# Rows of B and C of a batch 2 KB apart in DRAM, in a tensor allocated first

**Profile.** The page is one execution under the profiler, slowest core; times in us unless marked ns, Lnnn a source line. Parts: engine busy times, 40 slices in busy tenths (PEclk is TensorE's granted clock), DMA queues, the critical chain, the costliest instruction groups (busy, mean ns, idle before and its releaser), DMA issues.

```text
span 1521.7 us, 24707 instructions
## 1 busy us (share of the span) xinstructions
PE 1087.4 (71%) x5712; PEld 650.5 (43%) x5713; DVE 924.3 (61%) x1589; ACT 628.6 (41%) x1131; POOL 686.6 (45%) x561
## 2 busy tenths in 40 slices
PE   3676778877877777786787777874642069999990
PEld 1232444544544444543543444542532046666650
DVE  5995475476576577556657567557676623333436
ACT  4564444444444444443544444452445712222210
POOL 0004675676676676565677566570002811111110
PEclk9686988898898998898999988897765579999995
DMA  9805998889999979999979999995324422222218
GB/s 343 280 3 105 186 162 181 184 160 198 186 177 167 184 171 183 186 174 164 186 175 184 184 177 156 190 142 207 144 101 149 159 91 84 86 85 84 83 55 338
DMA packets 139640, 245.56 MB, mean 161 GB/s; under 512 B 15536, under 2 KB 40624, under 8 KB 139616
## 3 DMA queue, kind: packets, MB, share of 16 engines
q1 hardware_dynamic: 131632, 222.46, 68.9%
q0 software_dynamic: 5680, 18.65, 3.3%
q10 hardware_dynamic: 2304, 4.20, 0.7%
HBM read 203.49 MB, written 41.75 MB: 161 GB/s over the span
## 4 chain that ended last, share of the span: by engine, by line
DMA 28%; PE 23%; SPq 22%; issue 12%; DVE 9%; ACT 3%; POOL 1%; DVEq 0%; ACTq 0%; POOLq 0%
DMA q_parts<-parts 10%; SPq L403 9%; SPq L400 8%; DMA Cs<-bc_rows 6%; DMA k_parts<-parts_b 6%; PE bank L1231 5%; PE bank L1213 5%; PE bank L1214 5%; DMA Bs<-bc_rows 4%; SPq L426 4%; DMA o_r<-pair_y 1%; PE bank L1201 1%; PE bank L951 1%; DVE h L1387 1%; PE bank L1157 1%
## 5 line engine op out<-in xcount | busy, mean ns | idle before, releaser
L568 POOL TENSOR_TENSOR hC<-h,Cs 128x512 f32<-128x512 f32 x256 | 329.4, 1287 | 234.0 <-DMA Cs<-bc_rows 126.9
L761 ACT ACTIVATE bank<-delta,negA 128x512 f32 (+1 forms) x256 | 176.9, 691 | 461.5 <-DVE h L1387 459.8
L1013 PE MATMUL bank<-hC,identF 128*128 128x512 f32 x512 | 315.2, 701 | 39.9 <-ACT uy L749 35.8
L1387 DVE TENSOR_TENSOR_SCAN h<-bank,dBu 128x512 f32<-128x512 f32 x256 | 307.3, 1211 | 1.1 <-POOL dBu L561 1.1
L1369 DVE TENSOR_TENSOR dBu<-bank,Bs 128x512 f32<-128x512 f32 x128 | 87.9, 687 | 256.0 <-DMA Bs<-bc_rows 232.7
L561 POOL TENSOR_TENSOR dBu<-du,Bs 128x512 f32<-128x512 f32 x128 | 162.4, 1269 | 78.8 <-DMA Bs<-bc_rows 66.0
L1056 PEld LDWEIGHTS bank<-vf,pT 128*128 128x128 f32 x1280 | 190.1, 212 | 11.6 <-issue 9.7
L1056 PE MATMUL bank<-vf,pT 128*128 128x33 f32 x1280 | 184.2, 281 | 0.0
L1406 DVE TENSOR_REDUCE mx<-bank 128x1 f32<-128x128 f32 (+3 forms) x256 | 113.4, 481 | 49.1 <-PE bank L1030 48.6
L1213 PE MATMUL bank<-wg,e_xT 128*128 x468 | 141.5, 315 | 0.0
L1214 PE MATMUL bank<-wu,e_xT 128*128 x468 | 141.4, 315 | 0.0
(11 more groups left out here) (226 smaller groups left out, 1759.1 us busy)
## 6 DMA issues: line engine op xcount, KB each, us to landing
Bs<-bc_rows SPq DMA_DIRECT2D x256, 256.0 KB, 10.4
Cs<-bc_rows SPq DMA_DIRECT2D x256, 256.0 KB, 10.6
slots_x<-zeros SPq DMA_DIRECT2D x1, 10023.0 KB, 38.4
e_x<-slots_x SPq DMA_DIRECT2D x39, 257.0 KB, 3.3
q_st<-q_parts SPq DMA_DIRECT2D x64, 128.0 KB, 6.5
k_st<-k_parts SPq DMA_DIRECT2D x64, 128.0 KB, 5.1
o_r<-pair_y SPq DMA_DIRECT2D x16, 512.0 KB, 10.0
wg<-in_wg_t SPq DMA_DIRECT2D x8, 704.0 KB, 9.8
```

Source lines behind the costliest of these rows:

```text
L568: nc.gpsimd.tensor_tensor(hC[:, n % NHC], h[:, n % NH], Cs[n % NCC][:], ALU.mult).then_inc(hC_done, 1)
L761: nc.scalar.activation(ps_dA[(n + 2) % NDA][:], delta[:, nx % 2], ACT.Exp, scale=negA[:, nx % NG, (n + 2) % NST:(n + 2) % NST + 1]).then_i ...
L1013: mm(ps_y[:], identF[:], hC[:, n % NHC], start=n == 0, stop=n == NST - 1, skip_group_check=True).then_inc(y_acc, 1)
L1387: v.tensor_tensor_scan(h[:, n % NH], ps_dA[n % NDA][:], dBu[:, n % NDB], 0.0, ALU.mult, ALU.add).then_inc(scan_done, 1)
```

**Old kernel.**

- time, median of 3 (lowest, highest): 1522.05 us (1515.4, 1522.69)
- profiled execution: time, span: 1523.52 us, 1521.7 us
- busy: TensorE, VectorE, GpSimd, ScalarE: 1087.4, 924.3, 686.6, 628.6 us
- DMA traffic, mean rate: 245.56 MB, 161 GB/s
- loads of B and of C: 256 each, 256 KB each
- main loop, about: 130 to 1010 us

**Computes.**

```
x_dbl = einsum('ke,bel->bkl', x_proj_w, u)      # u: 512 channels
Bm, Cm = x_dbl[:, DR:DR+16], x_dbl[:, DR+16:]   # (batch, 16, 512 steps)
...
def step(state, xs):                            # over the 512 steps
    d_t, B_t, C_t, u_t = xs
    dA = exp(d_t[..., None] * A)
    state = state * dA + (d_t * u_t)[..., None] * B_t[:, None, :]
    y_t = einsum('ben,bn->be', state, C_t)
```

**Change tried.** The tensor of rows is laid out as (batch, row, step) in place of (row, batch and step), and is allocated ahead of the other three internal DRAM tensors, not third of four. The rows of one batch, 8 KB apart before, are 2 KB apart, and the 32 rows of a batch are one stretch of 64 KB. Sizes, the number and order of the DMAs, and their semaphores stay.

```diff
+        bc_rows = nc.dram_tensor("bc_rows", (NB, NBC, S), F32, kind="Internal").ap()
         slots_x = nc.dram_tensor("slots_x", (TILES * P, EW), F32, kind="Internal").ap()
         q_parts, k_parts = (nc.dram_tensor(n, (P, 2, S), F16, kind="Internal").ap() for n in ("q_parts", "k_parts"))
-        bc_rows = nc.dram_tensor("bc_rows", (NBC, TOK), F32, kind="Internal").ap()
         pair_y = nc.dram_tensor("pair_y", (2 * TOK + P, E), F32, kind="Internal").ap()
...
             def load_B(n, b):
-                sp.dma_start(Bs[n % NBB][:], bc_rows[n:n + 1, bass.ds(b * S, S)].broadcast_to([P, S])).then_inc(d_B[n % NBB], 16)
+                sp.dma_start(Bs[n % NBB][:], bc_rows[b, n:n + 1].broadcast_to([P, S])).then_inc(d_B[n % NBB], 16)
 
             def load_C(n, b):
-                sp.dma_start(Cs[n % NCC][:], bc_rows[NST + n:NST + n + 1, bass.ds(b * S, S)].broadcast_to([P, S])).then_inc(d_C[n % NCC], 16)
+                sp.dma_start(Cs[n % NCC][:], bc_rows[b, NST + n:NST + n + 1].broadcast_to([P, S])).then_inc(d_C[n % NCC], 16)
 
             for b in range(NB):
                 sp.wait_ge(f_xdev, b + 2)
-                sp.dma_start(bc_rows[:, b * S:(b + 1) * S], xd[0:NBC, b * S:(b + 1) * S]).then_inc(d_rows[b > 0], 16)
+                sp.dma_start(bc_rows[b], xd[0:NBC, b * S:(b + 1) * S]).then_inc(d_rows[b > 0], 16)
```

**Effect.** Run time went down by 9.0%.

The kernel after takes 1387.45 us (median of 4 runs, 1385.98 to 1388.75), before 1522.37 us (median of 4, 1515.4 to 1530.24). The ratio is 0.9097, with a 95% interval of 0.9067 to 0.9127: 9% faster. The profiled execution after took 1385.98 us with a span of 1384.0 us.

What follows compares the result with a forecast made beforehand. The prediction took the DMA engines to bound the kernel from 130 to 1010 us. Taking about 23 us, a tenth of VectorE's 232.7 us wait for B, off 1522 us gave 1499, rounded to 1500 us, range 1430 to 1545 us.

Steps and rivals of the forecast that it cites:

- What limits the kernel before: Main loop, 130 to 1010 us: the place read, not the number of bytes, sets the rate, about 175 GB/s against 345.
- first reading: From 130 to 1010 us the DMA engines bind the kernel, being 0.83 to 1.03 busy in every stretch.
- That rows 8 KB apart act as one: Loads of B and C: if memory serves places 8 KB apart from one part, loads 2 KB apart overlap better; no size.
- How much of it is won: VectorE's wait for rows of B: a tenth of 232.7 us goes, about 23 us, as engines take loads in order.
- The argument against a gain: Batches' rows start 4 KB apart yet B lands in 10.1 and 10.4 us; time stays 1522 us; within 0.5%: chance 0.29.
- Slower because neighbours collide: Landing of loads grows from 10.4 to about 10.7 us, 26 us more, 1548 us; slower by over 0.5%: chance 0.23.

**Why the prediction was wrong in its size.**

**The cause.** The gain comes from the distance between the rows that successive loads read. With rows 2 KB apart in the tensor's old place the kernel took 1388.14 us, as with the whole change (1387.45 us); with the tensor moved ahead but the rows still 8 KB apart it took 1469.99 us, where the kernel before took 1503.1 us. Each load of a row of B or C reads the same 2 KB of DRAM 128 times, once for each partition: 512 loads of 256 KB are about 134 of the 203.49 MB that the page before counts as read. When all loads of a batch were made to read one single row (the other rows left out of the computation), a load landed in 10.5 us and the kernel took 1522.3 us. The kernel before, with 32 different rows 8 KB apart, was hardly better (10.4 us to landing, 1510.31 us on that chip). When loads alternated between just two rows 2 KB apart, they landed in 4.0 us and the kernel took 1389.95 us. So the loads of one row came only so fast, rows 8 KB apart in the old place shared that limit as if they were one, and neighbours did not.

**What limits the kernel before: right in its conclusion, not in its first reading.** The prediction held that the place read, not the number of bytes, sets the rate of the main loop. With the same bytes, packets and destinations the rate from 250 to 310 us was 173 GB/s before and 175 GB/s with the single row, but 217 GB/s with rows 2 KB apart in the old place and 214 GB/s with two of them in turn: only the places read differ. Its opening, that the DMA engines bind the loop because they are 0.83 to 1.03 busy, does not carry that. With the single row 1 KB further in, the main loop had the rate of the unshifted one (178 and 177 GB/s) at a busy share of 0.80 and not 0.98.

**That rows 8 KB apart act as one: right, as far as it goes.** The prediction named it as a condition, and the runs bear it out for this tensor as it lay. It is no rule: with all rows 1 KB further in and still 8 KB apart the kernel took 1389.79 us, and with the tensor made longer but no row moved 1505.83 us.

**How much of it is won: the step that failed.** The prediction took the DMA engines' fixed order of loads as a reason for little overlap, and put the gain at a tenth of the 232.7 us that VectorE waited for rows of B, 23 us. That tenth had no row behind it. Of the wait 0.6 us were left: 232.1 us went. Two rows in turn were enough for that: loads go out as B and C in turn, with more than one in flight, and once they read places that do not share the limit, DMA holds 3% of the chain that ended last, with no load of B or C among its main lines. An estimate shows how little was needed. A step of the loop loads 512 KB of B and C; 256 steps took 891.6 us before, about 150 GB/s, and 754.4 us after, about 178 GB/s. The loop now asks for about a fifth more than the rows gave before, and they give it.

**Where the rest went: not asked.** The prediction did not ask what would bound the loop then. VectorE's wait for ScalarE's copy of du into PSUM, made once a turn (L809), grew from 22.8 to 87.8 us, and the scan's wait for GpSimd's dBu from 1.1 to 39.4 us, 103.3 us in all. So 232.1 - 103.3 = 128.8 us remained, with 7.2 us less of VectorE's own busy time 136.0 us; the stretch of its products with B became 137.2 us shorter, where 23 us were forecast. The whole wait as the most that can be won, 1522 - 232.7 = 1289 us, and from there back by an estimate of the next bound, would have been the better sum. The lower end of the range, 1430 us, had no working.

**TensorE's clock: not the cause.** The clock granted to TensorE from 250 to 310 us rose from 0.86 before to 0.97 after. With the single row it was 0.91 there, and the kernel took 1522.3 us; with rows 2 KB apart, 1 KB further in, it was 0.94, and the kernel took 1388.92 us.

**The argument against a gain: no evidence.** Batches whose rows start 4 KB apart landed alike, and the prediction read this as a sign that place does not matter. But within each batch the rows of successive loads were whole multiples of 8 KB apart, so both stretches had the same distances, and the comparison said nothing about them.

**Slower because neighbours collide: did not happen.** Neighbours in turn landed in 4.0 us. The growth of the landing from 10.4 to 10.7 us that priced this at 1548 us had no row behind it, and the forecast range ended at 1545 us, short of it.

**Padding.** The Trainium skill, in "DMA: Bandwidth & Descriptors", section "Latency and other measured facts", reports for copies between DRAM tensors, 128 rows in each, that the rate falls from 207 to 103 GB/s as the pitch (the distance from row to row) grows from 512 KiB to 4 MiB, and that 4 KiB of padding restore it while 192 B do not; it advises to pad the pitch or to lay tiles out contiguously, and marks the reason, an aliasing of memory channels, as not verified. The remedy agrees with this case, though the transfers differ: 2 KB of padding (rows 10 KB apart) gave 1390.97 us against 1510.31 us, contiguous rows in the old place 1388.14 us against 1503.1 us. The sizes that the Trainium skill names there would not have warned here, where 8 KB between the rows of successive loads was enough.

**What stays open.** By which rule memory assigns addresses was not settled. The guess that memory serves blocks of at most 2 KB from different parts, so that a shift of 1 KB splits a row over two of them, is not borne out: the single row shifted by 1 KB stayed slow (1516.26 us). Why the shift separates rows 8 KB apart, and why moving the tensor ahead with the old distance gave about 2% (ratio 0.9794, interval 0.9756 to 0.9831), no run here explains.

**What to carry to other kernels.**

Where a row in DRAM is loaded again and again onto all partitions and the DMA engines look full at half the rate that they show elsewhere, and an engine waits for these loads, compare with a run in which every load reads the same row: if that is hardly slower (here 1522.3 against 1510.31 us), the rows behave as one. Then lay the rows that successive loads read next to each other, or pad their pitch (here 8 KB to 10 KB), before work is spent on the number of loads. Which distances are slow has to be tried: here a shift by 1 KB was enough to mend 8 KB. For the sum, take away the whole wait and look for the next bound; do not scale it by a guess.

**What the runs showed of the hardware that was not expected.**

- The busy share of the DMA engines did not measure what they moved: with one row read by all loads 175 GB/s came with 0.98 busy, with that row 1 KB further in 175 GB/s with 0.76, and after the change 208 GB/s came with 0.70.
- 1 KB of offset changed the time of a kernel with rows 8 KB apart from 1503.1 to 1389.79 us, and that of one with rows 2 KB apart not (1387.45 and 1388.92 us).
- Where loads landed late, the queue that issues them was held up too. The median issue of a load of B by SyncE took 1057 ns before (1156 ns with one row read by all loads) and 333 ns after. The rows before and then after, with the least, the median and the longest issue in ns:

```profile
L400 SPq DMA_DIRECT2D Bs<-bc_rows x256: 332/1057/2098, 65.6 to 1010.0; - x128
```

```profile
L400 SPq DMA_DIRECT2D Bs<-bc_rows x256: 327/333/1584, 65.3 to 876.5; - x128
```
